# One transposing pass for the quantised rows of the last head pair, with VectorE joining the parts and taking the result out of PSUM

## The chip, the cores and the metric

The kernel runs on one core of a Trainium2 chip. The metric is the device time of one execution in microseconds (us), the median of several; lower is better. PE is the matmul engine, DVE is VectorE, ACT is ScalarE, POOL is GpSimd and SP issues the transfers.

## The reference

One transformer block on x of 2048 rows by 128 columns: layer norm, causal attention with 16 heads of 64 columns, a residual, a second layer norm, and a dense layer with quantised input and ternary weights, again with a residual. Cut to what matters here:

```
x = x + attention(layernorm(x))            # 16 heads, causal, then @ Wo + bo
h = layernorm(x)
scale = maximum(act_scale, 1e-05)
x_int = clip(round(h / scale), -127, 127)
x_dq  = nan_to_num(x_int * scale, posinf=1e4, neginf=-1e4)
w     = ternary_weight - 1                 # 128 x 128, entries -1, 0, 1
out   = x + (x_dq @ w.T + bias)
```

Everything is float32.

## The kernel before

The heads are taken in eight pairs. A pair is 40 units: block b of 512 queries (b = 0 to 3) has 4(b+1) units, one for each 128 keys. For a unit PE makes the scores of both heads (L779, L782, into the PSUM tiles `st`), ACT takes the exponential into one of five `probs` buffers (L936), POOL masks it on the diagonal (L1350) and adds one head into `acc` (L1373, L1377), DVE adds the other head in blocks 2 and 3 (L1106, L1110), and PE multiplies with v into `o_ps` (L800). PE also makes, ahead of time, the row maxima of the next pair; in the last pair there is none, and the stretch that these had is free for the second half of the network.

Order is written out by hand. Each engine runs `step(pair, s)` for s = 8, 9, ...; step s issues on PE the scores of unit s, the products with v of the units before, and then one event from a table. In the last pair the table `LAST_EVENTS` says at which step PE does which event, `LAST_WORK` what DVE does besides, and `LAST_HELP` and `LAST_ROOTS` what ACT does. DVE takes its share of PE's event of step s-1 first in step s, then the sum of a unit, then its entry of `LAST_WORK`. Every engine runs its own list strictly in order, and semaphores tie the lists together.

The second half of the network is done by blocks of 512 rows, in the last pair, between the units of block 3:

- `measure` (DVE, L1128 and L1133: mean and variance), a square root on ACT (L917), `invert` (DVE, five short instructions L1145 to L1173; the last makes `drift`), `normalise` (ACT, four instructions L924), `round` (DVE, L1183).
- `clip` (DVE): `unclipped` = rounded value times scale (L1195); `above` is its positive part limited from above (L1200), `below` its negative part limited from below (L1202); then `add_bias` adds the dense layer's bias to the residual rows in `x_sb` (L1214). For block 2 the bias is left to the clip of block 3.
- `qturn`: PE turns the block, with an identity as the other operand, into a bank of `max`: four matmuls for `above` (L731), and four for `below` (L736) that add to the first. ACT copies the result to `quantT` (L912).
- `prod`: PE multiplies `quantT` with the weights (L744); DVE adds the residual (L1046) into `xn`, and SP sends it out (L614).

A float32 matmul of 128 columns shows as two instructions in the trace; a transpose (L725) shows as one. For block 3 `qturn` and `prod` are split into halves of 256 columns in two banks. Before that, `heads` (PE L676, DVE L1029 and L1035) finishes the attention of block 3 from the sums that PE takes of `acc` (L813).

The order on PE around the change: `qturn` 0 stands at step 27 and `prod` 0 at step 28, after the products with v; `qturn` 1 at 35 and `prod` 1 at 36; `heads` at 41, `qturn` 2 at 42, `prod` 2 at 48, `qturn` 3 at 49, `prod` 3 at 50. On DVE `invert` 1 stands at step 27 and `invert` 2 at step 35.

Of the kernel before, what the change touches and what calls it, by code (L numbers as in the profile page):

```python
# [53 lines left out]
P = 128  # L54
# [48 lines left out]

LAST_EVENTS = {
    27: ("qturn", 0, 0), 28: ("prod", 0, 0), 34: ("xturn", 0, 3), 35: ("qturn", 0, 1), 36: ("prod", 0, 1),
    41: ("heads", 0, 3), 42: ("qturn", 0, 2), 48: ("prod", 0, 2), 49: ("qturn", 0, 3),
    50: ("prod", 0, 3),
}

# [5 lines left out]
    16: ("measure", 0), 19: ("invert", 0), 21: ("measure", 1), 22: ("round", 0), 24: ("clip", 0), 27: ("invert", 1),  # L115
    29: ("round", 1), 31: ("measure", 2), 32: ("clip", 1), 35: ("invert", 2), 38: ("round", 2), 39: ("clip", 2),
    43: ("measure", 3), 46: ("invert", 3), 47: ("round", 3), 48: ("clip", 3),
}
LAST_HELP = {
    20: ("normalise", 0), 28: ("normalise", 1), 37: ("normalise", 2), 41: ("root set", 3), 46: ("normalise", 3),  # L120
# [109 lines left out]
def build(nc, x, wq, wk, wv, wo, bo, tw, fbias, ascale, out):  # L230
    with ExitStack() as ctx:
# [10 lines left out]
        with nc.sbuf_tensor("x_sb", [P, TILES, DIM], F32) as x_sb:  # L242
# [96 lines left out]

        pool_chain = sem("pool_chain")  # L340

        unclipped, above_even, below_even, quantT = (
            v_sb[0].rearrange("p t c -> p (t c)")[:, BLOCK * n:BLOCK * (n + 1)] for n in range(4))
        above = [above_even, w_raw.rearrange("p n c -> p (n c)")]
        below = [below_even, yT[:, 0:BLOCK]]

        ACC_POOL = [PER_BLOCK * (b + 1) - 1 for b in range(BLOCKS)]
        ACC_POOL0 = [sum(ACC_POOL[:b]) for b in range(BLOCKS)]
# [292 lines left out]
        def _(pe):  # L641
# [25 lines left out]
            def event(kind, pair, arg, before):  # L667
# [53 lines left out]
                elif kind == "xturn":  # L721
                    pe.wait_ge(drained["out"], BLOCKS * (PAIRS - 1))
                    for r in range(PER_BLOCK):
                        at = slice(P * r, P * (r + 1))
                        mm = pe.transpose(misc[:, at], yT[:, BLOCK * arg:BLOCK * (arg + 1)][:, at], ident[:, :])  # L725
                    mm.then_inc(filled["xturn"], 1)
                elif kind == "qturn":
                    pe.wait_ge(quant_done, 2 * arg + 1)
                    for to, at in last_banks(kind, arg):
                        for c in range(at.start, at.stop, P):  # L730
                            pe.matmul(to[:, c:c + P], above[arg % 2][:, c:c + P], ident[:, :], start=(c == at.start),  # L731
                                      stop=False, skip_group_check=True)
                    pe.wait_ge(quant_done, 2 * arg + 2)
                    for to, at in last_banks(kind, arg):
                        for c in range(at.start, at.stop, P):
                            mm = pe.matmul(to[:, c:c + P], below[arg % 2][:, c:c + P], ident[:, :], start=False,  # L736
                                           stop=True, skip_group_check=True)
                        mm.then_inc(filled[kind], 1)
                elif kind == "prod":
                    pe.wait_ge(twt_done, 1)  # L740
                    for n, (to, at) in enumerate(last_banks(kind, arg)):
                        pe.wait_ge(drained["qturn"], arg + n + 1)
                        for c in range(at.start, at.stop, P):
                            mm = pe.matmul(to[:, c:c + P], quantT[:, c:c + P], twT[:, :], start=True, stop=True,  # L744
                                           skip_group_check=True)
                        mm.then_inc(filled[kind], 1)
# [135 lines left out]
        def _(act):  # L882
            def event(kind, pair, arg):
# [19 lines left out]
                elif kind == "shift":  # L903
# [1 line left out]
                    wait(act, qy_in[arg % 2], pair.count(2 * QY_DMAS, (arg // 2) * QY_DMAS))  # L905
                    wait(act, filled["shift"], pair.count(BLOCKS, arg + 1))
                    act.mul(shift[arg % 2][:, :], misc[0:2 * PER_BLOCK, 0:P], -1.0).then_inc(drained["shift"], 1)
                elif kind == "qturn":
                    wait(act, filled["prod"], arg or None)
                    for n, (to, at) in enumerate(last_banks(kind, arg)):  # L910
                        act.wait_ge(filled["qturn"], arg + n + 1)
                        act.copy(quantT[:, at], to[:, at]).then_inc(drained["qturn"], 1)  # L912

            def take_root(ts, n):

# [81 lines left out]
        def _(dve):  # L997
            def event(kind, pair, arg):
# [28 lines left out]
                elif kind == "heads":  # L1027
# [3 lines left out]
                    for n, (bank_of, h, rs) in enumerate(head_banks()):  # L1031
# [6 lines left out]
                        if n < 3:  # L1038
                            link(ins)
                    ins.then_inc(drained["out"], 1)  # L1040
                elif kind == "prod":
                    ts = slice(PER_BLOCK * arg, PER_BLOCK * (arg + 1))
                    for n, (bank_of, at) in enumerate(last_banks(kind, arg)):
# [148 lines left out]
            def clip(b):  # L1192
                ts = block_tiles(b)
                xq = xn[:, ts.start:ts.stop, :].rearrange("p t d -> p (t d)")
                link(dve.tensor_scalar(unclipped[:, :], xq, ROUND, scale_used[:, :], ALU.subtract, ALU.mult))  # L1195
                if b >= 2:
                    dve.wait_ge(filled["qturn"], b - 1)
                else:
                    dve.wait_ge(w_done, PAIRS)
                dve.tensor_scalar(above[b % 2][:, :], unclipped[:, :], 0.0, top[:, :], ALU.max, ALU.min  # L1200
                                  ).then_inc(quant_done, 1)
                dve.tensor_scalar(below[b % 2][:, :], unclipped[:, :], 0.0, bottom[:, :], ALU.min, ALU.max  # L1202
                                  ).then_inc(quant_done, 1)
                dve.wait_ge(quant_done, 2 * b + 2)
                if b == BLOCKS - 1:
                    add_bias(BLOCKS - 2)
                if b != BLOCKS - 2:
                    add_bias(b)

            def add_bias(b):  # L1210
# [49 lines left out]
            def step(pair, s):  # L1260
# [22 lines left out]
                if pair.is_last:  # L1283
# [6 lines left out]
                        round_off(b)  # L1290
                    elif work == "clip":
                        clip(b)

            all_steps(step)


# [142 lines left out]
```

## Time and profile before

| | |
|---|---|
| median of 3 runs | 871.43 us (871.07 to 871.58) |
| the profiled execution | 872.33 us, of which 870.6 us span |
| PE busy | 844.7 us, 97% of the span |
| DVE busy | 708.9 us, 81% |
| ACT busy | 386.5 us, 44% |
| POOL busy | 498.6 us, 57% |

The span runs from the first to the last instruction that the profiler recorded; the execution's own time has 1.7 us more around it. Busy shares are averages over the whole span; the change touches the last 60 us of it only.

### The profile page before, as it was taken

To read this page: it belongs to the slowest core of one execution; us is meant where nothing else is said; L and a number is where in the kernel's file an instruction comes from. 1 tells how busy PE (TensorE), PEld (TensorE's weight loads), DVE (VectorE), ACT (ScalarE), POOL (GpSimd) and SP (SyncE) were. 2 spreads that over 40 slices of the span, in tenths; PEclk is the share of its full clock that TensorE was granted. 3 is DMA by queue.
4 is the path that set the end of the run, shared out by engine and by line. 5 is a ranking of instruction groups with operands and counts; after the bars stand their busy time and mean duration, and the time that the engine had idled before them with its cause. 6 is when DMAs were issued, how large, how long until landed. Compare 5 with 4: busy or idle time off the path is not lost.

```text
span 870.6 us, 13166 instructions
## 1 busy us (share of the span) xinstructions
PE 844.7 (97%) x3993; PEld 510.2 (59%) x3993; DVE 708.9 (81%) x1696; ACT 386.5 (44%) x566; POOL 498.6 (57%) x474
## 2 busy tenths in 40 slices
PE   4898999999999999999999999999999999999996
PEld 3555555566556555566656665665655655556556
DVE  6876989777887889778887789868887799878786
ACT  4543443445444444444444444344444444435752
POOL 5755547654567456665466555665456654674661
PEclk9999999999999999999999999999999999999997
DMA  3213351233303341152302334053211534010000
GB/s 88 49 26 75 74 152 32 70 86 74 73 14 92 84 118 50 31 124 63 74 23 64 85 80 116 13 118 74 61 37 32 117 74 122 14 48 27 3 22 26
DMA packets 40279, 56.71 MB, mean 65 GB/s; under 512 B 6928, under 2 KB 17168, under 8 KB 39696
## 3 DMA queue, kind: packets, MB, share of 16 engines
q1 hardware_dynamic: 40208, 55.86, 26.4%
q8 instruction: 32, 0.52, 0.3%
q14 instruction: 39, 0.32, 0.1%
HBM read 4.33 MB, written 1.05 MB: 6 GB/s over the span
## 4 chain that ended last, share of the span: by engine, by line
PE 91%; DVE 3%; POOL 3%; issue 1%; ACT 1%; DMA 0%; POOLq 0%; DVEq 0%; ACTq 0%
PE o_ps L800 28%; PE max L763 17%; PE st L779 14%; PE st L782 14%; PE misc L719 3%; PE misc L696 3%; POOL acc L1377 2%; PE misc L649 2%; PE misc L650 2%; PE misc L651 2%; PE misc L662 1%; PE misc L664 1%; PE misc L663 1%; DVE part_max L1079 1%; PE max L731 1%
## 5 line engine op out<-in xcount | busy, mean ns | idle before, releaser
L1377 POOL TENSOR_TENSOR acc<-acc,probs 128x512 f32<-128x512 f32 (+5 forms) x256 | 340.0, 1328 | 197.6 <-ACT probs L936 183.1
L936 ACT ACTIVATE probs<-st 128x1024 f32<-128x1024 f32 (+1 forms) x320 | 281.3, 896 | 369.5 <-PE st L782 366.0
L1079 DVE TENSOR_REDUCE part_max<-max 128x1 f32<-128x512 f32 x384 | 253.9, 682 | 49.2 <-PE max L763 46.6
L800 PE MATMUL o_ps<-probs,v 128*64 128x512 f32 (+3 forms) x1280 | 270.8, 542 | 1.3 <-POOL probs L1350 1.0
L1110 DVE TENSOR_TENSOR acc<-acc,probs 128x512 f32<-128x512 f32 (+2 forms) x190 | 164.8, 867 | 2.2 <-POOL probs L1350 1.6
L800 PEld LDWEIGHTS o_ps<-probs,v 128*64 128x64 f32 x1280 | 76.7, 136 | 128.0 <-issue 87.4
L1373 POOL TENSOR_TENSOR acc<-probs 128x512 f32<-128x512 f32 (+2 forms) x32 | 54.1, 1690 | 89.1 <-ACT probs L936 89.1
L1350 POOL TENSOR_SCALAR_AFFINE_SELECT probs<-probs 128x256 f32<-128x256 f32 x128 | 61.0, 477 | 51.6 <-ACT probs L936 51.3
L1084 DVE TENSOR_REDUCE part_max<-max 128x1 f32<-128x256 f32 (+1 forms) x188 | 76.6, 408 | 9.5 <-PE max L763 9.0
L1085 DVE CUSTOM_DVE_ANT_0 junk<-max,mask_qk 128x128 f32<-128x128 f32 x252 | 70.2, 279 | 4.4 <-PE max L763 4.3
L1004 DVE TENSOR_TENSOR stage<-misc,stage 128x512 fp32r<-128x512 f32 x56 | 38.6, 690 | 41.8 <-ACT stage L889 40.9
L779 PE MATMUL st<-qx_1a,kx_1a 128*128 128x512 f32 (+2 forms) x160 | 60.2, 376 | 0.0
L779 PE MATMUL st<-qx_0a,kx_0a 128*128 128x512 f32 (+2 forms) x160 | 59.6, 372 | 0.0
L779 PE MATMUL st<-qx_0b,kx_0b 128*128 128x512 f32 (+2 forms) x160 | 58.5, 366 | 0.0
L779 PE MATMUL st<-qx_1b,kx_1b 128*128 128x512 f32 (+2 forms) x160 | 58.4, 365 | 0.0
L763 PE MATMUL max<-kx_0a,qx_0a 128*128 128x512 f32 (+2 forms) x158 | 54.6, 422 | 3.6 <-DVE part_max L1079 2.7
L763 PE MATMUL max<-kx_1a,qx_1a 128*128 128x512 f32 (+2 forms) x160 | 54.0, 416 | 0.0
L763 PE MATMUL max<-kx_0b,qx_0b 128*128 128x512 f32 (+2 forms) x158 | 51.4, 401 | 0.7 <-DVE part_max L1079 0.3
L763 PE MATMUL max<-kx_1b,qx_1b 128*128 128x512 f32 (+2 forms) x160 | 51.0, 400 | 0.0
L763 PEld LDWEIGHTS max<-kx_1b,qx_1b 128*128 128x128 f32 x160 | 27.4, 188 | 28.0 <-issue 11.7
L763 PEld LDWEIGHTS max<-kx_0a,qx_0a 128*128 128x128 f32 x158 | 28.4, 196 | 25.4 <-issue 12.9
L1054 DVE STREAM_TRANSPOSE recip<-misc 128x512 f32<-128x512 f32 x31 | 22.2, 717 | 24.9 <-PE misc L697 24.9
(207 smaller groups left out, 1280.2 us busy)
## 6 DMA issues: line engine op xcount, KB each, us to landing
kx_1a<-stage SPq DMA_DIRECT2D x32, 128.0 KB, 2.3
kx_1b<-stage SPq DMA_DIRECT2D x32, 128.0 KB, 2.3
qx_1a<-stage SPq DMA_DIRECT2D x32, 128.0 KB, 2.3
qx_1b<-stage SPq DMA_DIRECT2D x32, 128.0 KB, 2.3
v<-xn SPq DMA_DIRECT2D x4, 1024.0 KB, 4.7
kx_0a<-stage SPq DMA_DIRECT2D x24, 128.0 KB, 2.3
kx_0b<-stage SPq DMA_DIRECT2D x24, 128.0 KB, 2.3
qx_0a<-stage SPq DMA_DIRECT2D x24, 128.0 KB, 2.3
```

The source lines that it names most:

```text
L763: pe.matmul(to[:, 0:w], qx[pair.parity][h][:, BLOCK * b + P * r:BLOCK * b + P * (r + 1)], kx[pair.parity][h][:, BLOCK * ch:BLOCK * ch + w] ...
L779: pe.matmul(to[:, c0:BLOCK], kx[pair.parity][h][:, keys], qx[pair.parity][h][:, BLOCK * b + c0:BLOCK * (b + 1)], start=True, stop=False, s ...
L782: mm = pe.matmul(to[:, c0:BLOCK], ky[pair.parity][h][:, keys], qy[b % 2][h][:, c0:BLOCK], start=False, stop=True, skip_group_check=True)
L800: mm = pe.matmul(o_ps[HEAD * h:HEAD * (h + 1), c0:BLOCK], v_sb[pair.parity][:, j, HEAD * h:HEAD * (h + 1)], probs[u % RING][:, h, c0:BLOCK ...
L936: act.activation(probs[u % RING][:, :, c0:BLOCK], st_ps[u % 2][:, :, c0:BLOCK], ACT.Exp, scale=SCALE).then_inc(probs_done, 1)
L1079: dve.tensor_reduce(part_max[:, b, row, ch:ch + 1], logits[:, :], AX.X, ALU.max).then_inc(max_taken, 1)
L1084: dve.tensor_reduce(part_max[:, b, row, b:b + 1], logits[:, 0:P * r], AX.X, ALU.max)
L1085: dve.tensor_tensor_reduce(out=junk[row % 2][:, :], in0=logits[:, P * r:P * (r + 1)], in1=mask_qk[:, :], scale=1.0, scalar=LOWEST, op0=ALU ...
L1110: dve.tensor_tensor(to[:, c0:BLOCK], to[:, c0:BLOCK], probs[u % RING][:, B, c0:BLOCK], ALU.add).then_inc(acc_shared, 1)
L1350: pool.affine_select(out=tile, in_=tile, compare_op=ALU.is_ge, fill=0.0, base=0, pattern=[[0, 2], [1, P]], channel_multiplier=-1).then_inc ...
L1373: pool.tensor_tensor(to[:, :, c0:BLOCK], probs[(u - 1) % RING][:, heads, c0:BLOCK], probs[u % RING][:, heads, c0:BLOCK], ALU.add).then_inc ...
L1377: pool.tensor_tensor(to[:, :, c0:BLOCK], to[:, :, c0:BLOCK], probs[u % RING][:, heads, c0:BLOCK], ALU.add).then_inc(acc_pool, 1)
```

## The change

DVE now joins the two limited parts before PE turns them. `clip` makes `above` as before, and one instruction with two tensor inputs then computes min(`unclipped`, 0) + `above` into `quant`. PE turns `quant` with four transposes in place of eight matmuls. DVE, no longer ACT, takes the turned block out of PSUM, and limits it from below (max with `bottom`) in the same instruction. The bias of block 2 is added in its own clip, that of block 3 in an entry of `LAST_WORK` at step 50, and `qturn` 2 moves from step 42 to step 43, which changes nothing in PE's order, but puts DVE's share of it behind `measure` 3.

```diff
- 41: ("heads", 0, 3), 42: ("qturn", 0, 2), 48: ("prod", 0, 2), 49: ("qturn", 0, 3),
+ 41: ("heads", 0, 3), 43: ("qturn", 0, 2), 48: ("prod", 0, 2), 49: ("qturn", 0, 3),
...
  43: ("measure", 3), 46: ("invert", 3), 47: ("round", 3), 48: ("clip", 3),
+ 50: ("bias", 3),
...
  elif kind == "qturn":                                   # PE
-     pe.wait_ge(quant_done, 2 * arg + 1)
+     pe.wait_ge(quant_done, arg + 1)
      for to, at in last_banks(kind, arg):
          for c in range(at.start, at.stop, P):
-             pe.matmul(to[:, c:c + P], above[arg % 2][:, c:c + P], ident[:, :], start=(c == at.start),
-                       stop=False, skip_group_check=True)
-     pe.wait_ge(quant_done, 2 * arg + 2)
-     for to, at in last_banks(kind, arg):
-         for c in range(at.start, at.stop, P):
-             mm = pe.matmul(to[:, c:c + P], below[arg % 2][:, c:c + P], ident[:, :], start=False,
-                            stop=True, skip_group_check=True)
+             mm = pe.transpose(to[:, c:c + P], quant[arg % 2][:, c:c + P], ident[:, :])
          mm.then_inc(filled[kind], 1)
...
- elif kind == "qturn":                                   # ACT
-     wait(act, filled["prod"], arg or None)
-     for n, (to, at) in enumerate(last_banks(kind, arg)):
-         act.wait_ge(filled["qturn"], arg + n + 1)
-         act.copy(quantT[:, at], to[:, at]).then_inc(drained["qturn"], 1)
...
+ elif kind == "qturn":                                   # DVE
+     wait(dve, filled["prod"], arg or None)
+     for n, (bank_of, at) in enumerate(last_banks(kind, arg)):
+         dve.wait_ge(filled["qturn"], arg + n + 1)
+         dve.tensor_scalar(quantT[:, at], bank_of[:, at], bottom[:, :], None, ALU.max
+                           ).then_inc(drained["qturn"], 1)
...
  link(dve.tensor_scalar(unclipped[:, :], xq, ROUND, scale_used[:, :], ALU.subtract, ALU.mult))   # clip, DVE
+ link(dve.tensor_scalar(above[:, :], unclipped[:, :], 0.0, top[:, :], ALU.max, ALU.min))
...
- dve.tensor_scalar(above[b % 2][:, :], unclipped[:, :], 0.0, top[:, :], ALU.max, ALU.min
-                   ).then_inc(quant_done, 1)
- dve.tensor_scalar(below[b % 2][:, :], unclipped[:, :], 0.0, bottom[:, :], ALU.min, ALU.max
-                   ).then_inc(quant_done, 1)
- dve.wait_ge(quant_done, 2 * b + 2)
- if b == BLOCKS - 1:
-     add_bias(BLOCKS - 2)
- if b != BLOCKS - 2:
+ dve.scalar_tensor_tensor(out=quant[b % 2][:, :], in0=unclipped[:, :], scalar=0.0, in1=above[:, :],
+                          op0=ALU.min, op1=ALU.add).then_inc(quant_done, 1)
+ dve.wait_ge(quant_done, b + 1)
+ if b < BLOCKS - 1:
      add_bias(b)
```

Where DVE's new share of `qturn` 1 stands, before and after; `x_sb<-misc` is its share of an earlier transpose, `acc<-acc,probs` the sums of units, `inv`, `fix` and `drift` are `invert` 2, and `xn<-max` is its share of `prod` 1. DVE's list before:

```order
L1025 TENSOR_TENSOR x_sb<-misc,x_sb 128x512
L1110 TENSOR_TENSOR acc<-acc,probs 128x512
L1145 RECIPROCAL inv<-root 128x4
L1146 SCALAR_TENSOR_TENSOR fix<-mean_var,inv 128x4
L1148 SCALAR_TENSOR_TENSOR fix<-fix,root 128x4
L1150 RECIPROCAL inv<-fix 128x4
L1173 SCALAR_TENSOR_TENSOR drift<-mean_var,inv 128x4
L1110 TENSOR_TENSOR acc<-acc,probs 128x512
L1046 TENSOR_TENSOR xn<-max,x_sb 128x512
L1110 TENSOR_TENSOR acc<-acc,probs 128x512
```

DVE's list after the change at the same place:

```order
L1014 TENSOR_TENSOR x_sb<-misc,x_sb 128x512
L1105 TENSOR_TENSOR acc<-acc,probs 128x512
L1140 RECIPROCAL inv<-root 128x4
L1141 SCALAR_TENSOR_TENSOR fix<-mean_var,inv 128x4
L1143 SCALAR_TENSOR_TENSOR fix<-fix,root 128x4
L1145 RECIPROCAL inv<-fix 128x4
L1168 SCALAR_TENSOR_TENSOR drift<-mean_var,inv 128x4
L1034 TENSOR_SCALAR v<-max,columns 128x512
L1105 TENSOR_TENSOR acc<-acc,probs 128x512
L1041 TENSOR_TENSOR xn<-max,x_sb 128x512
L1105 TENSOR_TENSOR acc<-acc,probs 128x512
```

The new row `v<-max,columns` (the eviction into `quantT`, which lies in the tile `v`) stands behind all five instructions of `invert` 2. The same row for block 0 stands in the same way behind `invert` 1.

PE's list at the very end before, from `qturn` 2 on (`ident` is the identity, `w_raw` and `yT` hold the parts of block 3, `twT` the weights):

```order
L731 MATMUL max<-ident,v 128x128 x4
L736 MATMUL max<-ident,v 128x128 x4
L744 MATMUL max<-twT,v 128x128 x4
L731 MATMUL max<-ident,w_raw 128x128 x2
L731 MATMUL st<-ident,w_raw 128x128 x2
L736 MATMUL max<-ident,yT 128x128 x2
L736 MATMUL st<-ident,yT 128x128 x2
L744 MATMUL max<-twT,v 128x128 x2
L744 MATMUL st<-twT,v 128x128 x2
```

PE's list at the very end after the change:

```order
L731 MATMUL max<-ident,v 128x128 x4
L738 MATMUL max<-twT,v 128x128 x4
L731 MATMUL max<-ident,w_raw 128x128 x2
L731 MATMUL st<-ident,w_raw 128x128 x2
L738 MATMUL max<-twT,v 128x128 x2
L738 MATMUL st<-twT,v 128x128 x2
```

The three rows of the second pass (L736) are gone, and the order of the rest is the same.

DVE's list at the very end before, from the first of the three clip instructions of block 3:

```order
L1195 TENSOR_SCALAR v<-xn,columns 128x512
L1200 TENSOR_SCALAR w_raw<-v,columns 128x512
L1202 TENSOR_SCALAR yT<-v,columns 128x512
L1214 TENSOR_TENSOR x_sb<-x_sb,fbias_sb 128x512 x2
L1046 TENSOR_TENSOR xn<-max,x_sb 128x512
L1046 TENSOR_TENSOR xn<-max,x_sb 128x256
L1046 TENSOR_TENSOR xn<-st,x_sb 128x256
```

DVE's list at the same place after the change:

```order
L1190 TENSOR_SCALAR v<-xn,columns 128x512
L1191 TENSOR_SCALAR v<-v,columns 128x512
L1196 SCALAR_TENSOR_TENSOR w_raw<-v 128x512
L1041 TENSOR_TENSOR xn<-max,x_sb 128x512
L1034 TENSOR_SCALAR v<-max,columns 128x256
L1034 TENSOR_SCALAR v<-st,columns 128x256
L1206 TENSOR_TENSOR x_sb<-x_sb,fbias_sb 128x512
L1041 TENSOR_TENSOR xn<-max,x_sb 128x256
L1041 TENSOR_TENSOR xn<-st,x_sb 128x256
```

The two biases have left the place behind the clip, the evictions stand ahead of the bias of block 3, and the last two rows are what the last transfers wait for in both.

## Rows read from the trace of the kernel before

**Rows 1.** The page's first line.

```profile
span 870.6 us, 13166 instructions
```

**Rows 2.** PE, timeline: start us, us, engine, line, operation, tiles, [idle before <- releaser].

```profile
823.97 1.16 PE L744 MATMUL max<-twT,v 128*128 128x128 f32 x8
...
838.37 0.66 PE L725 MATMUL misc<-ident,yT 128*128 128x128 f32 x4
...
839.79 1.05 PE L731 MATMUL max<-ident,w_raw 128*128 128x128 f32 x8
840.68 1.06 PE L736 MATMUL max<-ident,yT 128*128 128x128 f32 x8
...
844.45 1.16 PE L744 MATMUL max<-twT,v 128*128 128x128 f32 x8
```

**Rows 3.** DVE, timeline, the stretch of blocks 0 and 1.

```profile
822.46 0.16 DVE L1173 SCALAR_TENSOR_TENSOR drift<-mean_var,inv 128x4 f32<-128x4 f32 x1
...
825.16 0.69 DVE L1046 TENSOR_TENSOR xn<-max,x_sb 128x512 f32<-128x512 f32 x1 [1.93 <-PE max L744]
...
841.76 1.73 DVE L1110 TENSOR_TENSOR acc<-acc,probs 128x512 f32<-128x512 f32 x1
843.41 0.16 DVE L1145 RECIPROCAL inv<-root 128x4 f32<-128x4 f32 x1
...
844.45 1.11 DVE L1173 SCALAR_TENSOR_TENSOR drift<-mean_var,inv 128x4 f32<-128x4 f32 x1
```

**Rows 4.** POOL, timeline.

```profile
823.31 1.27 POOL L1377 TENSOR_TENSOR acc<-acc,probs 128x512 f32<-128x512 f32 x1 [1.31 <-ACT probs L936]
...
841.65 1.29 POOL L1377 TENSOR_TENSOR acc<-acc,probs 128x512 f32<-128x512 f32 x1 [1.76 <-ACT probs L936]
...
844.28 1.27 POOL L1377 TENSOR_TENSOR acc<-acc,probs 128x512 f32<-128x512 f32 x1
...
850.18 1.43 POOL L1377 TENSOR_TENSOR acc<-acc,probs 128x512 f32<-128x512 f32 x1
```

**Rows 5.** ACT, timeline.

```profile
822.21 1.03 ACT L936 ACTIVATE probs<-st 128x1024 f32<-128x1024 f32 x1 [0.34 <-PE st L782]
...
841.83 0.59 ACT L912 COPY v<-max 128x512 f32<-128x512 f32 x1 [0.25 <-PE max L736]
842.69 1.03 ACT L936 ACTIVATE probs<-st 128x1024 f32<-128x1024 f32 x1 [0.28 <-PE st L782]
846.36 0.81 ACT L936 ACTIVATE probs<-st 128x768 f32<-128x768 f32 x1 [2.65 <-PE st L782]
847.07 1.63 ACT L924 ACTIVATE xn<-x_sb,drift,inv 128x128 f32<-128x128 f32 x4
```

**Rows 6.** Windows: stretch, its length, busy us by engine, then granted clock (PEclk).

```profile
857.60:860.80 3.20, 1.52 (x12) 1.16 (x10) 1.98 (x12) 1.66 (x4) 0.00 (x0) 1.00 0.01 3
861.00:867.60 6.60, 5.23 (x24) 5.24 (x24) 4.04 (x8) 0.74 (x2) 0.00 (x0) 0.50 0.14 40
```

**Rows 7.** DVE, timeline, from the clip of block 2 to the end.

```profile
850.41 1.48 DVE L1202 TENSOR_SCALAR v<-v,columns 128x512 f32<-128x512 f32 x1
853.33 0.21 DVE L1029 RECIPROCAL rec<-st 128x8 f32<-128x8 f32 x1 [1.44 <-PE st L813]
...
858.89 0.18 DVE L1145 RECIPROCAL inv<-root 128x4 f32<-128x4 f32 x1 [1.02 <-ACT root L917]
...
861.74 0.49 DVE L1200 TENSOR_SCALAR w_raw<-v,columns 128x512 f32<-128x512 f32 x1
...
867.93 0.42 DVE L1046 TENSOR_TENSOR xn<-st,x_sb 128x256 f32<-128x256 f32 x1 [0.40 <-PE st L744]
```

**Rows 8.** ACT, timeline, its copy for block 2.

```profile
858.08 0.58 ACT L912 COPY v<-max 128x512 f32<-128x512 f32 x1 [5.23 <-PE max L736]
```

**Rows 9.** PE, timeline, the last block.

```profile
862.37 1.20 PE L731 MATMUL max<-ident,w_raw 128*128 128x128 f32 x4 [2.43 <-DVE w_raw L1200]
...
865.92 1.15 PE L744 MATMUL max<-twT,v 128*128 128x128 f32 x4
```

More of the change, by code:

```diff
@@ L340, in build @@
         pool_chain = sem("pool_chain")
-        unclipped, above_even, below_even, quantT = (
+        unclipped, above, quant_even, quantT = (
             v_sb[0].rearrange("p t c -> p (t c)")[:, BLOCK * n:BLOCK * (n + 1)] for n in range(4))
-        above = [above_even, w_raw.rearrange("p n c -> p (n c)")]
-        below = [below_even, yT[:, 0:BLOCK]]
+        quant = [quant_even, w_raw.rearrange("p n c -> p (n c)")]
         ACC_POOL = [PER_BLOCK * (b + 1) - 1 for b in range(BLOCKS)]
@@ L1292, in step @@
                         clip(b)
+                    elif work == "bias":
+                        add_bias(b)
             all_steps(step)
```

## The prediction

> **What bounds the kernel now.** I read the page first: PE is busy almost all of the span [rows 1], so the first question is where in the last pair PE is still what everything waits for. The timeline of PE answers it up to about 846 us: the rows of block 0 and block 1 [rows 2] stand without idle time in front, PE goes from one to the next. Here an instruction less on PE can be time won, provided that nothing else is late instead. DVE is the candidate for that: its timeline shows 1.93 us of idle time before 825.16, and none between 841.76 and 845.56 [rows 3]. From 846.36 the path leaves PE: an exponential waits for scores, four normalising instructions of ACT follow at once at 847.07, the next exponential stands behind them [rows 5]. From 853.33 on everything is one chain, in which DVE waits 1.44 us for PE's sums, 1.02 us for ACT's root [rows 7], and PE waits 2.43 us for the clip [rows 9]. In that last chain every instruction counts.
>
> **The change part by part.**
>
> *PE's saving.* Two passes of a block take from 839.79 to 841.74, 1.95 us; four transposes take 0.66 us [rows 2]. That is 1.29 us less for each of the blocks 0 and 1, while PE is the bound.
>
> *The eviction.* ACT takes 0.59 us for a block out of PSUM [rows 5]. No row shows DVE doing this form; the nearest takes a 128x512 tile out of PSUM and adds a second tensor in 0.69 us [rows 3]. I take 0.69, with 0.59 as the lower bound. It is not the 0.1 us that matters, but the queue that it now stands in. The Trainium skill (VectorE: DVE Perf Modes, the section on the TRN2 errata) gives a PSUM read 120 cycles and one for each element on VectorE, 172 on ScalarE; worked out for 512 elements that is an estimate of 0.66 us against 0.57 us, which speaks against moving this work to VectorE, and with it the forecast would be 872.6 in place of 872.7.
>
> *Block 0.* Before, PE starts prod 0 at 823.97 [rows 2]; with 1.29 us less it is ready at 822.68. The eviction that it waits for now stands on DVE behind invert 1, whose last instruction starts at 822.46 and ends at 822.62 [rows 3]. But PE's saving also moves POOL: the exponential that starts at 822.21 [rows 5] comes at 820.92, and POOL's sum, which starts at 823.31 right behind it [rows 4], comes at 822.02 and lasts 1.27 us, to 823.29. A sum on POOL and an instruction of DVE with two tensors in SBUF exclude each other: the same last instruction of invert 2 took 1.11 us instead of 0.16 and ended at 845.56, with POOL's sum at 845.55; the sum of DVE at 841.76 took 1.73 us and ended 0.55 us behind POOL's, which ended at 842.94 [rows 3, 4]. So invert 1 now ends at 823.3, the eviction at 824.0, and PE starts 0.14 us later (as from 862.23 to 862.37 [rows 7, 9]), at 824.14: 0.2 us later than before. Nothing of the 1.29 us is left. Bounds: not blocked, 822.62 + 0.69 + 0.14 = 823.45, a gain of 0.5; blocked one short instruction earlier, a loss of 0.6.
>
> *Block 1.* Prod 1 started at 844.45, long after ACT's copy had ended at 842.42 [rows 2, 5]; the copy had 2 us to spare. Now PE is ready at about 843.2, and the eviction stands behind a DVE sum that ends at 843.49 and five instructions of invert 2 [rows 3]. The sum is tied to POOL's at 841.65, so it doesn't come earlier. POOL's next sum (844.28) moves up only to about 844.0, because its mask must wait for that DVE sum, so that invert 2 is blocked again until 845.2 to 845.6. With the eviction and the signal PE starts at 846.0 to 846.4; I take 846.05, **1.6 us later** than before, block 0's 0.2 included. Bounds: invert 2 never blocked, 843.41 + 1.04 + 0.16 + 0.69 + 0.14 = 845.44, 1.0 later, or 0.5 with the gain in block 0; blocked early and block 0 bad too, 2.4 later. Queued behind prod 1 on PE are the next scores; their exponential (846.36), the normalising (847.07) and what follows all move with it.
>
> *The clock.* PE now stands idle from 843.4 to 846.05. The granted clock was 1.00, 2.4 GHz, from 857.6 to 860.8 while PE was busy 1.52 of 3.20 us; behind that it was 0.50, 1.2 GHz [rows 6]. The new idle stretch is as empty, so I expect the same fall. What then stands on the path is prod 1 and the scores up to 846.36, 1.91 us at full clock; later matmuls lie beside the 1.63 us of normalising [rows 5]. Between 0 (no fall) and 1.9 (it covers all of that) I take 1.2, since the fall may come in the middle of it.
>
> *Clip and bias.* For blocks 0 and 1 the joining instruction takes 0.69 as DVE's other instructions with two tensors; it delays only DVE work that waits for POOL anyway, and is in the figures above. For block 2 it stands where the second limit stood at 850.41, which ended at 851.89, 0.28 us behind POOL's sum at 851.61 [rows 4, 7]. With two tensors it ends 0.55 behind, and holds POOL's last sum, and so PE's sums, by **0.3** (0 to 0.7, if POOL loses its turn twice). The bias of block 2 follows it; 0.69 us, hidden in DVE's 1.44 us of idle time before 853.33 [rows 7].
>
> *The last chain.* Measuring ends at 858.89 - 1.02 = 857.87 [rows 7]. ACT's root stood behind the copy of 858.08 to 858.66 [rows 8]; without it the root is done at about 858.2, but DVE's own eviction now fills DVE until about 858.5, so invert 3 starts 0.4 us earlier. The joining adds 0.69 + 0.04 = 0.73 to the clip before PE may start. From there, before, PE needed 865.92 - 862.37 = 3.55 us to the product [rows 9]; now two transposes at half clock (about 0.8, against 1.20 for four parts of a pass [rows 9]), an eviction of 256 columns (0.42 [rows 7]) and 0.18 for two signals, 1.40 us. The product and its last sum keep their 2.43 us to 868.35. The bias of block 3 and the residual of block 2 lie beside PE's 1.40 and 1.15 us. Together 0.4 - 0.73 + 2.15 = **1.8 us won**. Bounds: root unchanged, 1.4; the last transposes and products at full clock as well, 3.0.
>
> *Sum.* +1.6 + 1.2 + 0.3 - 1.8 = +1.3 us. The profiled execution had 872.33, so it would have 873.6; it lay 0.9 above the median of the runs, and the difference goes to that: 871.43 + 1.3 = **872.7 us**. All lower bounds give 0.5 + 0 + 0 - 3.0 = -2.5, all upper ones 2.4 + 1.9 + 0.7 - 1.4 = +3.6.
>
> **The rivals.**
>
> *The evictions stay hidden.* If DVE were free when PE has turned a block, both savings stood: -2.6 - 1.8 = -4.4, 867.0 us; if one of them does, about 869. For it: DVE had 1.93 us of idle time near block 0 [rows 3]. Against it: DVE's order, which puts both evictions behind an inversion, and the stretch without idle time up to 845.56. Chance 0.15 with its half form.
>
> *The stall without the clock.* PE waits for the eviction, but keeps 2.4 GHz: +1.6 + 0.3 - 1.8 = +0.1, 871.5 us. For it: the rows show such a fall only in the last chain, not in the midst of the units. Against it: PE is at rest there for 2.6 us, longer than the 1.68 us between 857.6 and 860.8 [rows 6]. Chance 0.22.
>
> *Slower.* POOL's sum gets its turn ahead of an early instruction of invert 2, which puts prod 1 at about 846.6, and PE is then at 1.2 GHz for all of prod 1 and the scores: +2.2 + 1.9 + 0.5 - 1.8 = +2.8, 874.2 us. It decides from the point where stall and clock together exceed 3.2 us. For it: 845.56, where invert 2 was blocked before [rows 3]. Against it: the order of turns is a matter of a few hundredths of a us. Chance 0.23.
>
> **How the numbers follow.** The forecast has 0.40, from 871.9 to 873.5. A change under 0.2%, 1.7 us, can't be told from none, so *faster* is below 869.7 and *slower* above 873.2. Faster: the first rival, and a little of the second, 0.16. Slower: the third, 0.23, and 0.08 of the forecast, 0.31. Same: 0.53. The range leaves out the first rival's full form and the worst sums: 869.4 to 874.6.
>
> **What would show it.** Right: L731 for blocks 0 and 1 with four instructions in about 0.66 us; the eviction `v<-max` on DVE some 0.7 us long, behind `drift`; idle time on PE before prod 1 of over 2 us, released by DVE; ACT's normalising at 848 or later; a granted clock of 0.50 in a stretch near 848; from the last clip to the last sum some 1.8 us less than before. Wrong: evictions that end before PE is ready, an idle time before prod 1 under 1 us, a clock that stays at 1.00, or transposes that take as long as the matmuls of a pass.

## The result, and the profile after

The changed kernel took 874.5 us (median of 6 runs, 873.1 to 875.4) against 871.43 for the kernel before: the ratio is 1.0038, with an interval of 1.0023 to 1.0053. A repeat gave 874.32 against 871.42, ratio 1.0032 (1.0020 to 1.0045). It is slower by 2.8 to 3.3 us, where 1.3 us and no measurable change were forecast. The profiled execution took 873.54 us. Its page begins so (the span answers to [rows 1]):

```profile
span 871.8 us, 13071 instructions
...
PE 839.9 (96%) x3945; PEld 503.7 (58%) x3945; DVE 711.6 (82%) x1701; ACT 384.0 (44%) x561; POOL 500.1 (57%) x474
```

PE's busy time is 4.8 us lower than before (844.7), and the span is 1.2 us longer: the work that was saved on PE has become waiting. The timeline of PE shows where, beside [rows 2, 9] (the last rows are block 3):

```profile
818.78 0.60 PE L731 MATMUL max<-ident,v 128*128 128x128 f32 x4
...
823.69 1.13 PE L738 MATMUL max<-twT,v 128*128 128x128 f32 x8 [1.52 <-DVE v L1034]
...
839.47 0.60 PE L731 MATMUL max<-ident,w_raw 128*128 128x128 f32 x4
...
845.60 1.13 PE L738 MATMUL max<-twT,v 128*128 128x128 f32 x8 [2.74 <-DVE v L1034]
...
865.66 0.66 PE L731 MATMUL max<-ident,w_raw 128*128 128x128 f32 x2 [1.91 <-DVE w_raw L1196]
...
867.07 1.19 PE L738 MATMUL max<-twT,v 128*128 128x128 f32 x4 [0.32 <-DVE v L1034]
```

Both products of blocks 0 and 1 now have idle time in front that DVE's eviction ends. DVE's timeline, beside [rows 3, 7], shows what held the eviction (the first two rows are block 0):

```profile
821.91 0.96 DVE L1168 SCALAR_TENSOR_TENSOR drift<-mean_var,inv 128x4 f32<-128x4 f32 x1
822.80 0.74 DVE L1034 TENSOR_SCALAR v<-max,columns 128x512 f32<-128x512 f32 x1
...
841.76 1.41 DVE L1105 TENSOR_TENSOR acc<-acc,probs 128x512 f32<-128x512 f32 x1
...
843.89 0.90 DVE L1168 SCALAR_TENSOR_TENSOR drift<-mean_var,inv 128x4 f32<-128x4 f32 x1
844.72 0.74 DVE L1034 TENSOR_SCALAR v<-max,columns 128x512 f32<-128x512 f32 x1
...
856.38 0.21 DVE L1018 RECIPROCAL rec<-st 128x8 f32<-128x8 f32 x1 [2.84 <-PE st L807]
...
860.54 0.38 DVE L1128 BATCH_NORM_AGGREGATE mean_var<-stats 128x2 f32<-128x6 f32 x4
...
866.43 0.48 DVE L1034 TENSOR_SCALAR v<-max,columns 128x256 f32<-128x256 f32 x1 [0.20 <-PE max L731]
...
869.15 0.42 DVE L1041 TENSOR_TENSOR xn<-st,x_sb 128x256 f32<-128x256 f32 x1 [0.36 <-PE st L738]
```

PE had turned block 1 by about 840.1. The eviction stands behind `drift`, an instruction of 4 columns that takes 0.16 us where nothing holds it [rows 3]; it lasted 0.90 here (1.11 before, when no eviction waited for it) and ended when POOL's sum did. These are POOL's rows, beside [rows 4] (843.51 + 1.26 = 844.77, `drift` ends at 844.79; in block 0 POOL's two sums end at 822.86, `drift` at 822.87):

```profile
820.17 2.69 POOL L1371 TENSOR_TENSOR acc<-acc,probs 128x512 f32<-128x512 f32 x2 [1.92 <-ACT probs L925]
...
843.51 1.26 POOL L1371 TENSOR_TENSOR acc<-acc,probs 128x512 f32<-128x512 f32 x1
```

Windows of the new kernel, columns as in [rows 6]: the stall (PE's wait before prod 1), the 3.3 us behind it, and the last chain. The figure ahead of the DMA share is the granted clock: it fell to 0.50, 1.2 GHz, behind the stall, and was 0.50 in all of the last chain.

```profile
843.40:846.70 3.30, 1.10 (x9) 1.13 (x10) 2.55 (x6) 0.00 (x0) 1.29 (x2) 1.00 0.00 0
846.80:850.10 3.30, 3.30 (x12) 2.15 (x12) 1.82 (x3) 2.20 (x5) 1.23 (x2) 0.50 0.27 79
857.10:870.00 12.90, 6.90 (x31) 5.36 (x27) 10.93 (x35) 1.18 (x3) 0.00 (x0) 0.50 0.10 28
```

To compare two traces I count from the start of one exponential of ACT ahead of the changed stretch, since the last pair begins up to 3.5 us earlier or later from one execution to the next, whatever the kernel. It is this row in the trace of after; in that of before the same row stands at 814.73:

```profile
814.20 1.95 ACT L925 ACTIVATE probs<-st 128x1024 f32<-128x1024 f32 x2 [0.54 <-PE st L776]
```

From there, in us (worked out from the timelines; "sums" is the reciprocal that waits for PE's sums, "measured" the end of `measure` 3, "last sum" the end of DVE's last instruction):

```
               prod 0  prod 1   sums  measured  last sum  measured to last sum
before           9.24   29.72  38.60     43.14     53.62    10.48
after            9.49   31.40  42.18     46.72     55.37     8.65
difference      +0.25   +1.68  +3.58     +3.58     +1.75    -1.83
```

So the profiled pair differs by 1.75 us: 3.58 are lost up to the sums and 1.83 won back in the last chain. Two things are left to find out: what makes up the 3.58, and why the timed runs differ by about 3 and not by 1.75.

### The profile page after: what moved, and what is told of

Its sections match the earlier page's. It is cut to its first block, busy times and chain, and to the rows that moved or that the text cites. A ratio compares the mean times of both kernels' runs of the same rounds, so it can differ in the third digit from the quotient of the medians.

```text
span 871.8 us, 13071 instructions
## 1 busy us (share of the span) xinstructions
PE 839.9 (96%) x3945; PEld 503.7 (58%) x3945; DVE 711.6 (82%) x1701; ACT 384.0 (44%) x561; POOL 500.1 (57%) x474
## 3 DMA queue, kind: packets, MB, share of 16 engines
HBM read 4.33 MB, written 1.05 MB: 6 GB/s over the span
## 4 chain that ended last, share of the span: by engine, by line
PE 88%; DVE 5%; POOL 3%; issue 2%; ACT 1%; DMA 0%; POOLq 0%; ACTq 0%; DVEq 0%
PE o_ps L794 27%; PE max L757 17%; PE st L776 14%; PE st L773 14%; PE misc L719 3%; PE misc L696 3%; POOL acc L1371 2%; PE misc L649 2%; PE misc L650 2%; PE misc L651 2%; PE misc L662 1%; PE misc L664 1%; PE misc L663 1%; DVE part_max L1074 1%; DVE acc L1105 1%
```

## The experiments

No kernel here leaves out part of the computation; added idle matmuls write to a part of PSUM that nobody reads then. Ratios are against the kernel before, timed on the same chip; a ratio need not be the quotient of the two medians, and the table further down gives both.

**The halves of the change.** A list says which blocks are treated as in the change; the others keep two passes and ACT's copy. `last_two` has blocks 2 and 3, `first_two` has 0 and 1 and keeps the old places of `qturn` 2 and of the biases.

```diff
+ JOINED = [2, 3]            # first_two: [0, 1]
...
+ if arg in JOINED:          # PE
      pe.wait_ge(quant_done, clipped(arg + 1))
      ... pe.transpose(to[:, c:c + P], quant[arg % 2][:, c:c + P], ident[:, :])
+ else:
+     ... pe.matmul(to[:, c:c + P], hi[:, c:c + P], ident[:, :], ...)
+     ... pe.matmul(to[:, c:c + P], lo[:, c:c + P], ident[:, :], ...)
...
+ elif kind == "qturn" and arg not in JOINED:      # ACT
+     act.copy(quantT[:, at], to[:, at])
```

> The change for blocks 2 and 3 alone; blocks 0 and 1 keep two passes and ACT's copy. Theory (the evictions of blocks 0 and 1 stand behind an inversion on DVE, PE waits and its clock falls; the last chain gains 1.8 us): before + 0.3 - 1.8, about 869.9 us, ratio 0.998, PE waits for nothing before prod 0 and prod 1, the clock stays at 1.00 up to 850. Rival (in most executions the last chain stands at half clock and gains nothing, so that the loss of 3 us is the wait of blocks 0 and 1 by itself): as before, 871.4, ratio 1.000.

> The change for blocks 0 and 1 alone; blocks 2 and 3 keep two passes, ACT's copy and the old places of their biases. Theory: all of the loss and none of the gain, after + 1.5 to 1.8, about 876.2 us, ratio to before 1.0055; PE waits over 2 us before prod 1 and its clock is 0.50 behind that. Rival (the last chain gains nothing in most executions): as after, 874.5, ratio 1.0035. If VectorE's extra work in the last chain were the loss, as before, 871.4.

`first_two`: 874.04, ratio 1.0028 (1.0013 to 1.0042), which is 2.4 us slower (1.1 to 3.7). `last_two`: 870.54, ratio 0.9996 (0.9981 to 1.0010), 0.35 us faster (1.7 faster to 0.9 slower). The loss is that of blocks 0 and 1. The median of the runs of before beside them is 871.84, so that by the medians `last_two` is 1.3 us faster. The gain of blocks 2 and 3 can't be told from none in the timed runs. Both kernels came out nearer to the rival (871.4 and 874.5), in which the last chain gains nothing in most executions, than to the theory (869.9 and 876.2), by the ratios, and `first_two` by its time as well. The trace of `last_two` shows the gain all the same (DVE's timeline):

```profile
851.85 0.21 DVE L1043 RECIPROCAL rec<-st 128x8 f32<-128x8 f32 x1 [0.28 <-PE st L827]
...
856.01 0.38 DVE L1153 BATCH_NORM_AGGREGATE mean_var<-stats 128x2 f32<-128x6 f32 x4
...
864.62 0.42 DVE L1066 TENSOR_TENSOR xn<-st,x_sb 128x256 f32<-128x256 f32 x1 [0.36 <-PE st L758]
```

From 856.39 to 865.04 are 8.65 us, 1.83 less than before. In `first_two`, whose last chain is the old one, DVE's rows and the windows read:

```profile
859.59 0.38 DVE L1152 BATCH_NORM_AGGREGATE mean_var<-stats 128x2 f32<-128x6 f32 x4
...
869.18 0.42 DVE L1065 TENSOR_TENSOR xn<-st,x_sb 128x256 f32<-128x256 f32 x1
```

```profile
860.40:863.70 3.30, 1.13 (x8) 0.97 (x8) 2.66 (x11) 1.19 (x4) 0.00 (x0) 1.00 0.00 0
863.80:867.10 3.30, 2.88 (x13) 2.91 (x14) 2.74 (x5) 0.00 (x0) 0.00 (x0) 0.50 0.00 0
867.20:869.60 2.40, 1.56 (x12) 1.21 (x11) 0.84 (x2) 0.65 (x2) 0.00 (x0) 1.00 0.38 113
```

The same old chain takes 9.63 us here (859.97 to 869.60), not 10.48: the clock came back to 1.00 for its last part. The length of the old chain is not one number.

**Engine or pass.** `act01`: one pass in all blocks, but ACT copies blocks 0 and 1 as before. ACT's copy doesn't limit, so the limit from below moves into the clip.

```diff
- dve.tensor_scalar(above, unclipped, 0.0, top, ALU.max, ALU.min)
+ dve.tensor_scalar(above, unclipped, top, None, ALU.min)
...
- dve.scalar_tensor_tensor(out=quant, in0=unclipped, scalar=0.0, in1=above, op0=ALU.min, op1=ALU.add)
+ dve.scalar_tensor_tensor(out=quant, in0=above, scalar=bottom, in1=above, op0=ALU.max, op1=ALU.max)
...
+ elif kind == "qturn" and arg < 2:      # ACT
+     act.copy(quantT[:, at], to[:, at])
...
- elif kind == "qturn":                  # DVE
+ elif kind == "qturn" and arg >= 2:
```

> All four blocks with one pass, but ACT copies blocks 0 and 1 out of PSUM; the limit from below is moved into the clip, whose two instructions keep their kinds of operands, so that VectorE's clip costs what it costs in the changed kernel. Theory: no wait before prod 0 and prod 1, PE's 1.29 us saved twice, no fall of the clock before 850, the last chain as after: 871.4 - 2.4 + 0.3 - 1.8, about 867.5 us, ratio 0.9955. Rival (the joining instruction with its two tensors, which takes turns with POOL, and the moved bias are the loss): stays near 874, ratio 1.003.

867.65, ratio 0.9958 (0.9942 to 0.9974): 3.7 us faster than before. PE's rows of prod 0 and prod 1, and ACT's copy of block 1:

```profile
821.53 1.16 PE L738 MATMUL max<-twT,v 128*128 128x128 f32 x8
...
840.67 1.16 PE L738 MATMUL max<-twT,v 128*128 128x128 f32 x8
```

```profile
839.04 0.58 ACT L906 COPY v<-max 128x512 f32<-128x512 f32 x1
```

From the common exponential, prod 1 begins at 27.03, 2.69 earlier than before and 4.37 earlier than after, without idle time in front. The copy ends 1.05 us before PE needs it. One pass instead of two saves 2.7 us for the two blocks here, where the eviction is not late. The clip has the same kinds of instructions as in the changed kernel, and the bias of block 2 stands in the same place, so these two are not the loss, as the rival had it.

**The clock behind the stall.** `busy`: the changed kernel, with 12 matmuls that fill PE's wait for the eviction of block 1.

```diff
  elif kind == "prod":                   # PE
+     if arg == 1:
+         pe.wait_ge(drained["xturn"], 1)
+         for _ in range(12):
+             pe.matmul(misc[:, 0:P], twT[:, :], ident[:, :], start=True, stop=True, skip_group_check=True)
```

> The changed kernel with 12 idle matmuls of 128 columns on PE (into the free misc bank, which nobody reads) in the place where it waits before prod 1, about 2.6 us at full clock; the wait for the eviction itself stays. Theory: the granted clock stays at 1.00 behind the wait, and the exponentials of the last units come 1 to 1.9 us earlier: about 873.0 us, ratio 1.002. Rival (the fall of the clock behind the wait costs nothing, its work is hidden): as after, 874.5, ratio 1.0035.

872.38, ratio 1.0008 (0.9997 to 1.0020). PE's rows show the fill and prod 1, the window the clock behind it:

```profile
841.40 2.94 PE L739 MATMUL misc<-ident,twT 128*128 128x128 f32 x24
844.19 1.11 PE L744 MATMUL max<-twT,v 128*128 128x128 f32 x8
```

```profile
845.40:848.70 3.30, 3.30 (x20) 1.78 (x18) 2.07 (x4) 2.67 (x6) 1.70 (x2) 1.00 0.28 79
```

Prod 1 begins at 31.41 from the common exponential, as in after (31.40): the stall is the same. But the clock stays at 1.00, and PE's sums come at 40.87 instead of 42.18. The fall of the clock is worth 1.31 us at that place. At the last sum only 0.80 of it is left, since `heads` and `measure` took 0.5 us longer here (the granted clock is 0.50 from 853 to 857 us, in after 1.00); the timed runs are 1.9 to 2.1 us below those of after. Which part of that is the clock's alone I can't say.

**The place in DVE's list.** `ahead` leaves the eviction on DVE, but moves `invert` 1 and `invert` 2 one step later in DVE's table, so that they stand behind the eviction of their step.

```diff
- 27: ("invert", 1), ... 35: ("invert", 2),
+ 28: ("invert", 1), ... 36: ("invert", 2),
```

> The changed kernel with the inversions of blocks 1 and 2 one step later in VectorE's list, so that the evictions of blocks 0 and 1 stand ahead of them; the same work on the same engines. Theory (the place in the queue is the loss, not the engine): no wait before prod 0, under 1.4 us before prod 1, the clock stays at 1.00 up to 850, about 870 us, ratio 0.998 against before. Rival (the loss comes with the eviction on VectorE, wherever it stands): stays at 873.5 to 874.5, ratio 1.002 to 1.0035.

870.52, ratio 0.9992 (0.9978 to 1.0007): the loss against before is gone. The granted clock is 1.00 from 840 to 853 us. DVE's rows of block 1, then PE's of prod 1:

```profile
842.81 0.74 DVE L1034 TENSOR_SCALAR v<-max,columns 128x512 f32<-128x512 f32 x1
...
845.78 0.16 DVE L1168 SCALAR_TENSOR_TENSOR drift<-mean_var,inv 128x4 f32<-128x4 f32 x1
```

```profile
843.70 1.13 PE L738 MATMUL max<-twT,v 128*128 128x128 f32 x8 [1.12 <-DVE v L1034]
```

The eviction is no shorter; it only stands ahead of `drift`. Prod 1 begins at 28.78 from the common exponential (after 31.40) and the sums are at 38.41 (42.18). 1.12 us of waiting stay, behind DVE's sum that is tied to POOL's (POOL's ends at 842.34, DVE's at 842.89, 0.55 behind it as in [rows 3, 4]). So the place in the list makes up 2.62 of the 4.37 us by which prod 1 comes later than in `act01`; the other 1.75 go only where ACT takes the block.

**Joining or limiting in one instruction.** `oneclip`: as `act01`, but both limits in a single instruction with one tensor, in place of the two that `clip` has.

```diff
- dve.tensor_scalar(above, unclipped, 0.0, top, ALU.max, ALU.min)
- dve.scalar_tensor_tensor(out=quant, in0=unclipped, scalar=0.0, in1=above, op0=ALU.min, op1=ALU.add)
+ dve.tensor_scalar(quant, unclipped, bottom, top, ALU.max, ALU.min)
```

> One transposing pass for all blocks, a clip of a single instruction with both limits in place of two, ACT's copy for blocks 0 and 1, VectorE's eviction for blocks 2 and 3. Theory: as the variant with ACT's copies (867.65), less the joining instruction in the last chain (0.7 us) and the turn that it costs POOL in block 2 (0.3): 866.6 us, ratio 0.9945. Rival (the joining instruction is hidden): 867.6, ratio 0.9958.

867.24, ratio 0.9960 (0.9948 to 0.9972). In the timed runs it can't be told from `act01`, though its sums come 0.59 us sooner (35.98 from the common exponential against 36.57): by the ratio the rival's 0.9958 came nearer than the theory's 0.9945. From the end of measuring to the last sum it takes 8.15 us (856.30 to 864.45), 0.56 less than `act01` (8.71); between the sums and the end of measuring it took 0.38 longer, so that the last sum comes 0.77 sooner:

```profile
855.92 0.38 DVE L1133 BATCH_NORM_AGGREGATE mean_var<-stats 128x2 f32<-128x6 f32 x4
...
864.03 0.42 DVE L1046 TENSOR_TENSOR xn<-st,x_sb 128x256 f32<-128x256 f32 x1 [0.36 <-PE st L738]
```

**The last chain at the other clock.** Two kernels keep PE busy in the last chain: `oneclip_warm` with 8 idle matmuls on each side of prod 2, `before_warm` (the kernel before) with 10 behind prod 2.

```diff
+ def fill(n):
+     for _ in range(n):
+         pe.matmul(misc[:, 0:P], twT[:, :], ident[:, :], start=True, stop=True, skip_group_check=True)
...
+ if kind == "prod" and arg == 2:        # oneclip_warm: ahead of its wait
+     fill(8)
...
  # behind prod 2
+ if arg == 2:
+     fill(8)                            # before_warm: 10
```

> The same, with 8 idle matmuls on PE before and 8 behind prod 2 (into a bank that nobody reads), while PE waits in the last chain. Theory (the last transposes and products stand at half clock because PE was at rest before them): part of the last stretch rises to full clock, up to 1.2 us won, 865.8 us, ratio 0.9935. Rival (the idle matmuls come too late or stand in the way): 866.6 or more, ratio 0.9945 or above.

> The kernel before with 10 idle matmuls on PE behind prod 2 (into a bank that nobody reads), so that PE isn't at rest before the last two passes. Theory (the forecast priced the removed passes at 1.2 GHz, as in the one profile it had; at 2.4 GHz they cost half): the stretch from the end of the last measuring to the last sum falls from 10.48 us towards 9, so that the changed chain's 8.65 us wins under 0.5 us against it; the time falls by 0.5 to 1.5 us, ratio 0.9985. Rival (the clock of the last chain is not what sizes it): 10.48 us again, ratio 1.000.

`oneclip_warm`: 865.85, ratio 0.9944 (0.9926 to 0.9962), the fastest of all by its median, some 4.9 us (3.3 to 6.4) below before; its interval overlaps that of `oneclip`. Its chain takes 7.06 us (856.72 to 863.78), 1.09 less than in `oneclip`. DVE's rows and one window:

```profile
856.34 0.38 DVE L1142 BATCH_NORM_AGGREGATE mean_var<-stats 128x2 f32<-128x6 f32 x4
...
863.37 0.41 DVE L1055 TENSOR_TENSOR xn<-st,x_sb 128x256 f32<-128x256 f32 x1
```

```profile
858.90:862.20 3.30, 2.40 (x21) 2.03 (x19) 3.11 (x8) 0.46 (x2) 0.00 (x0) 1.00 0.00 0
```

`before_warm`: 870.58, ratio 0.9985 (0.9972 to 0.9999). The old chain, two passes and all, at full clock (the granted clock is 1.00 from 859.0 to 868.1 us):

```profile
859.04 0.38 DVE L1138 BATCH_NORM_AGGREGATE mean_var<-stats 128x2 f32<-128x6 f32 x4
...
867.61 0.42 DVE L1051 TENSOR_TENSOR xn<-st,x_sb 128x256 f32<-128x256 f32 x1
```

```profile
862.30:865.60 3.30, 3.10 (x28) 2.94 (x27) 3.11 (x7) 0.06 (x2) 0.00 (x0) 1.00 0.00 0
```

From 859.42 to 868.03 are 8.61 us, against 10.48 in the profiled execution of before, and against 8.65 of the changed chain at 1.2 GHz. In these profiles the old kernel has all that the change won in the last chain when its clock stays up. In the timed runs the idle matmuls won 1.3 us by the ratio (0.1 to 2.4) and 0.85 by the medians.

**Further profiles of the two kernels.** `after_again` was also timed (above); the other three are one execution each.

> The changed kernel once more, for a second profile and more times. Theory (stall 1.7, clock and POOL's turns 1.9, last chain -1.8 us, all the same in every execution; what varies is when the last pair begins and how long the last transfer takes): the stretch from the exponential of unit 25 to the end is again 57.6 us within 0.8, against 55.9 before, and the ratio of the times is nearer to 1.002 than to 1.004. Rival (the profiled executions were lucky, the typical one loses 3 us or more in that stretch): 58.9 us or more, ratio 1.0035 or above.

> The changed kernel, a third profile: 57.6 to 58.0 us in the same stretch if the two profiles are typical; 58.4 or more if a loss of 2.8 us is.

> The kernel before, for a second profile of it. If the profiled execution that the forecast rested on was a typical one, the stretch from the exponential of unit 25 to the end is again 55.9 us within 0.3 and the start of that exponential lies anywhere between 812.8 and 816. If it was an unlucky one (its half-clock stretches lay badly in the last chain), the stretch is 55.4 us or less, and the forecast's base for the last pair was too long.

> The kernel before once more, a third profile: 55.9 us within 0.3 in the same stretch if the first was typical, 55.4 or less if it was an unlucky one.

From the common exponential to the last sum, after takes 55.37, 55.68 and 55.42 us, before 53.62, 53.65 and 53.67. To the end of the span before takes 55.9 three times and after 57.6, 57.9 and 57.7: by what was written down for these runs, the first profiles were typical, and neither an unlucky profile of before (55.4 or less) nor a loss of 2.8 us or more (58.4 or more) in this stretch showed up. But the three profiles of before show the granted clock fall at the same places each time, so they repeat one case and don't say how often it comes. The profiled executions of before took 872.33, 872.25 and 872.34, each with a mean clock of 0.988, and all three lie 0.8 to 0.9 above the median of its first timed runs (0.4 to 0.5 above the 871.84 of those beside `last_two`); those of after took 873.54, 875.22 and 873.04, on both sides of its median.

## Why the prediction was wrong

**What was right, step by step.** PE's four transposes took 0.60 us (0.66 forecast). In block 0 nothing of the saving was left: `invert` 1 was held by POOL's sum, the eviction came behind it, and prod 0 began 0.25 us later (0.2 forecast). In block 1 prod 1 began 1.68 later (1.6), behind a `drift` that POOL held; `ahead` shows that the place in DVE's list is the larger part of it, `act01` that all of it goes with the copy on ACT. The clock fell to 0.50 behind the stall, at 846.8, in the midst of the units, which one of the rivals doubted; `busy` prices it at 1.31 (1.2). The clip of block 2, with its bias, cost 0.24 in `last_two`, where nothing else differs up to PE's sums (0.3). In the profiled pair the last chain gave 1.83 (1.8): the turn of block 3 began 0.24 us later behind the measuring (0.33 forecast, 0.73 - 0.4), and from there the last sum came 2.07 sooner (2.15). The profiled execution was to take 873.6, and took 873.54; that it is so close is luck: the sum was 0.45 us short, and the last pair began 0.53 us earlier in it than in before.

The eviction took 0.74 us, 0.69 was taken. The estimate from the Trainium skill (VectorE: DVE Perf Modes, the section on the TRN2 errata), worked out from its 120 cycles, was 0.66; the measurement decides, and the difference is not what cost the time.

**The step that failed** is the last of the sum: "it lay 0.9 above the median of the runs, and the difference goes to that". It carries the +1.3 us over to the median, as if the 0.9 us were an offset that both kernels share. The runs show that they don't share it: the profiled executions of before lie 0.8 to 0.9 above the median of its runs that was known then, and those of after, 873.04 to 875.22, on both sides of 874.5, with a mean of 873.93. The profiles differ by 1.75 to 2.03 us up to the last sum, the medians by 2.9 to 3.1. What makes up the 0.9 us and the 1 us or so between the two stays open. The traces show two places where executions of one kernel differ by the clock that they are granted.

The first is the last chain. "1.8 us won" was priced by one execution whose last passes all ran at 1.2 GHz [rows 6, 9]. The old chain has several lengths, 10.48 in the profiles of before, 9.63 in `first_two` and 8.61 in `before_warm`, and the bounds of the gain, 1.4 to 3.0, leave the last case out: against a chain of 8.61 the new one, at 8.65, gains nothing. This table sets the profiles against the timed runs, both as the difference to before in us (profile: from the common exponential to the end of the span):

```
               profile          ratio x 871.4    by the medians
after, again   +1.75, +2.06     +3.3, +2.8       +3.1, +2.9
first_two      +2.07            +2.4             +2.2
last_two       -0.61            -0.35            -1.3
act01          -3.90            -3.7             -4.2
busy           +0.95            +0.7             +0.5
ahead          -2.01            -0.7             -0.9
oneclip        -4.66            -3.5             -4.2
oneclip_warm   -5.58            -4.9             -5.6
before_warm    -1.77            -1.3             -0.85
```

By the ratios the timed run is worse than the profile in nine of the ten comparisons, by 0.65 us in the mean of all; by the medians in seven, by 0.34. (In the profile of `last_two` the last transfer took 3.23 us behind the last sum, against 2.25 in that of before, which hides 0.98 of its gain there.) All ten share the one profile of before, so this may say that its last chain was long for its kind; the two further profiles of before, with 10.50 each, did not show a shorter one.

The second place is ahead of the last pair, where the forecast did not look and all these kernels have the same instructions. Here are the windows from 60 to 100 us of before and of after, the granted clock again ahead of the DMA share:

```profile
60.00:100.00 40.00, 37.13 (x163) 22.17 (x163) 31.10 (x67) 14.98 (x22) 19.76 (x18) 0.96 0.27 64
```

```profile
60.00:100.00 40.00, 37.05 (x168) 21.57 (x167) 32.03 (x71) 14.99 (x22) 20.80 (x18) 1.00 0.28 68
```

Eight of the fourteen profiles have 0.96 there, all three of before among them, and in these the common exponential starts at 814.61 to 816.26; in the six with 1.00 it starts at 812.78 to 814.20. Profiles that all have this fall can lie above the median of the runs without anything being different in the last pair. The difference of 1.75 to 2.03 also lies at the lower end of the intervals of the timed runs (from 2.0 and 1.7 us), so that part of the rest may be scatter.

Which of the two it is isn't shown, since a timed run leaves no trace. Over the 75 executions of before whose clock is on record the mean clock varies from 0.984 to 0.996: 27 of them at 0.988 or less have a median of 872.05, 31 from 0.990 to 0.992 one of 871.01, 17 at 0.993 or more one of 871.31. By these medians only the executions with a low mean clock stand apart, and the mean doesn't say where the clock fell: in the profile of before half of the time at 1.2 GHz lies in the first 100 us. The matmuls of `before_warm`, which only hold the clock up in the last chain, make before faster, if barely (0.9985, 0.9972 to 0.9999). Why an execution keeps its clock in one case and not in another stays open.

**The second error is smaller, and all profiles show it.** The loss up to PE's sums was 3.58 in the profiled pair, and 3.79 and 3.53 in the other two profiles of after; 3.1 were forecast (1.6 + 1.2 + 0.3). Prod 1 came 1.68 to 1.72 later, as forecast; what came behind it, the clock and the clip of block 2, was put at 1.5 and took 1.81 to 2.07. By the terms 1.68 + 1.31 + 0.24 = 3.23 are accounted for in the profiled pair; the other 0.35 lies behind prod 1 and was not separated. With this error, 0.45 over the whole pair, the forecast would have been 873.2; the other 1.1 to 1.3 up to the 874.3 and 874.5 that were measured are the first one's.

**The rivals.** "Slower" was right in its time, 874.2, and not in its mechanism: prod 1 began 31.40 us behind the common exponential, not at 846.6, which is 31.87 (the forecast's 846.05 is 31.32), and it ran at full clock in 1.13 us. Its 2.8 us were not found in any profile either. "The evictions stay hidden" describes `act01` and `oneclip`, at 867.0 forecast and 867.65 and 867.24 measured: the time is there, but with the copy left on ACT.

## What to carry to other kernels

The price of an eviction on another engine is not its duration but what stands ahead of it in that engine's list: 0.74 against 0.58 us for the instruction, and 4.4 us for where prod 1 begins, 2.6 of which went when only the eviction's place in the list was changed. A chain in which PE is half idle has no one length (10.48, 9.63 and 8.61 us here for the old one), so price it at both levels of the clock. Before a difference of 1 us is put on a median, look at several executions, and at where each of them lost its clock, also far ahead of the change. Where a chain at the end leaves PE half idle, a few matmuls that nobody reads can be worth something too: 1.3 us here for the kernel before (0.1 to 2.4).

## What was not expected of the hardware

The old last chain with two passes at 2.4 GHz (8.61 us) is as short as the new one with one pass at 1.2 GHz (8.65). Eight idle matmuls on each side of prod 2 held the clock at 1.00 in a chain in which PE otherwise stood at 0.50, and shortened it by 1.09 us. DVE's eviction took 0.74 us for 512 columns and 0.48 for 256, so by an estimate from these two some 0.2 us of it don't depend on the size. The start of the last pair, with the same instructions ahead of it, differed by up to 3.5 us between executions (812.78 to 816.26), which is more than the whole effect that was studied; the later starts are those of the profiles in which the clock fell between 60 and 100 us.
